# Graph attention on sorted edges: five selected tiles a chunk from float32 one-hots, and scan terms in PSUM

### What does this kernel compute?

```python
h = jnp.maximum(_layernorm(x), 0.0)                       # x: (12500, 32)
xl = einsum('ni,nio->no', h, hetero_w[node_type]) + hetero_b[node_type]
ete = lrelu(edge_type_emb[edge_type])                     # 400000 edges, sorted by dst
eae = lrelu(edge_attr @ edge_attr_w)                      # (400000, 16)
alpha = lrelu(concat([xl[dst], xl[src], ete, eae]) @ att_w)
alpha = exp(alpha - segment_max(alpha, dst)[dst])
alpha = alpha / (segment_sum(alpha, dst)[dst] + 1e-16)
msg = concat([xl[src], eae]) @ lin_w * alpha
out = x + segment_sum(msg, dst)
```

### What was edited?

Every chunk selects five tiles, and GpSimd gathers the other 20. The table is kept once, in float32, and a tile is selected with seven float32 products. Their one-hots are float32 as well; ScalarE makes them as relu(1 - |code - group|), for the chunk after next, into one of two sets of buffers that lie in buffers free at that time. The terms of the scan of sums move from SBUF into the PSUM banks of the attribute products, so these products wait for the scan of the chunk before, and the products of signs, which share a bank with them, come after all selections and wait for the scan of their own chunk. Lines that begin with # below name the engine.

```diff
-TS = (4, 3, 4, 3, 4)
-TS_BEFORE = (0, 4, 7, 11, 14)
-TS_ITER = sum(TS)
-TSM = max(TS)
-SEL = CHUNKS * TSM
+TS = 5
+SEL = CHUNKS * TS
...
-        parts = sb("parts", [P, 3, NG, VW * GN], bf16)
+        sel_table = sb("sel_table", [P, NG, VW * GN])
...
-        terms = in_node_buf(2 * TG * P + T * VW, [VW, T + 1])
...
-        sel_onehot = dst_f[:, 0:NG * TSM * P // 2].bitcast(bf16).rearrange("p (g e) -> p g e", g=NG)
+        sel_parts = [[(0, 5, hm_all[:, 0:5 * SW]), (5, NG, dst_f[:, U * SW // 2:U * SW // 2 + 2 * SW])],
+                     [(0, 4, h_flat[:, 0:4 * SW]), (4, NG, hi_f[:, SIGN_W:SIGN_W + 3 * SW])]]
...
+        terms = ps_msg[:].rearrange("p a b -> p (a b)")[:, 0:VW * (T + 1)].rearrange("p (f t) -> p f t", f=VW)
...
# GpSimd
-                    for t in range(T - TS[u]):
+                    for t in range(T - TS):
...
# ScalarE (the copies that split the table into three bf16 parts go as well)
+            def select_onehots(i, u, k):
+                c = i * U + u
+                act.wait_ge(code_in[u], (i + 1) * 16)
+                if not isinstance(c, int) or c > 1:
+                    act.wait_ge(sel_mm, count((c - 1) * TS))
+                for g in range(NG):
+                    last = nc.scalar.activation(sel_onehot(k, g), code_sb[u], ACT.Abs,
+                                                bias=minus_group[:, g:g + 1])
+                last.then_inc(sel_dist_ready, 1)
+                act.wait_ge(sel_dist_ready, c + 1)
+                for _, _, near in sel_parts[k]:
+                    last = nc.scalar.activation(near, near, ACT.Relu, bias=one[:, 0:1], scale=-1.0)
+                last.then_inc(sel_onehot_ready, 1)
...
                 last.then_inc(signs_ready, 1)
+                if not isinstance(c, int) or c + 2 < CHUNKS:
+                    select_onehots(i if u < U - 2 else i + 1, (u + 2) % U, k)
...
# TensorE
                 for g in range(NG):
-                    for k in range(3):
-                        last = nc.tensor.matmul(ps_sel[:, j % 2, 0:VW * GN], sel_onehot[:, g, j * P:(j + 1) * P],
-                                                parts[:, k, g, :], start=(g == 0 and k == 0),
-                                                stop=(g == NG - 1 and k == 2))
+                    last = nc.tensor.matmul(ps_sel[:, j % 2, 0:VW * GN],
+                                            sel_onehot(k, g)[:, j * P:(j + 1) * P], sel_table[:, g, :],
+                                            start=(g == 0), stop=(g == NG - 1))
...
-                pe.wait_ge(msg_added, count(c))
+                pe.wait_ge(sums_ready, count(c))
                 pe.wait_ge(signs_summed, count(c + 1))
...
                 if not final:
-                    select(*after, 1)
-                    select(*after, 2)
-
+                    select(*after, 1, 1 - k)
+                    select(*after, 2, 1 - k)
+
+                if not final:
+                    for j in range(3, TS):
+                        select(*after, j, 1 - k)
                 pe.wait_ge(signs_ready, c + 1)
-                pe.wait_ge(msg_added, count(c + 1))
+                pe.wait_ge(sums_ready, count(c + 1))
                 for t in range(BPC):
                     last = nc.tensor.matmul(ps_signs, sign_hi[:, t, :], sign_lo[:, t, :], start=(t == 0),
                                             stop=(t == BPC - 1))
                 last.then_inc(signs_mm, 1)
-                if not final:
-                    for j in range(3, TS[after[1]]):
-                        select(*after, j)
...
# VectorE
-            def select_onehots(u, tiles, ready):
-
-                for g in range(NG):
-                    last = v.tensor_scalar(sel_onehot[:, g, tiles], code_sb[u][:, tiles], part_group[:, g:g + 1],
-                                           None, ALU.is_equal)
-                last.then_inc(ready, 1)
...
                 v.tensor_tensor_scan(sums[:].rearrange("p f t -> p (f t)"), keep[:].rearrange("p f t -> p (f t)"),
-                                     terms.rearrange("p f t -> p (f t)"), 0.0, ALU.mult,
+                                     ps_msg[:].rearrange("p a b -> p (a b)")[:, 0:VW * (T + 1)], 0.0, ALU.mult,
                                      ALU.add).then_inc(sums_ready, 1)
                 if not final:
-                    for j in range(3, TS[after[1]]):
+                    for j in range(3, TS):
                         need(k_take, at)
                         take_product(*after, j)
                         k_take = take_sum(*after, j)
```

More of the change, by code:

```diff
@@ L66, in gnn_kernel @@
     score_dram = nc.dram_tensor("score_dram", (N_PAD,), fp32, kind="Internal").ap()
-    sel_code_dram = nc.dram_tensor("sel_code_dram", (CHUNKS, TSM * P), mybir.dt.float16, kind="Internal").ap()
+    sel_code_dram = nc.dram_tensor("sel_code_dram", (CHUNKS, TS * P), mybir.dt.float16, kind="Internal").ap()
     rows_dram = nc.dram_tensor("rows_dram", (N_EDGES + N_PAD * BLOCK, RW), fp32, kind="Internal").ap()
@@ L89, in gnn_kernel @@
         node_id = sb("node_id", [P, NPP])
-        part_group = sb("part_group", [P, NG])
+        minus_group = sb("minus_group", [P, NG])
+        one = sb("one", [P, 1])
         group_row = sb("group_row", [MB, N7])
@@ L106, in gnn_kernel @@
         type_score = sb("type_score", [P, N_EDGE_TYPES])
-        parts = sb("parts", [P, 3, NG, VW * GN], bf16)
-        x_sb = parts[:].rearrange("p k g m -> p (k g m)").bitcast(fp32)[:, 0:NPP * F_IN].rearrange(
-            "p (n f) -> p n f", f=F_IN)
+        sel_table = sb("sel_table", [P, NG, VW * GN])
+        x_sb = sel_table[:].rearrange("p g m -> p (g m)")[:, 0:NPP * F_IN].rearrange("p (n f) -> p n f", f=F_IN)
         h = sb("h", [P, NPP, F_IN])
@@ L124, in gnn_kernel @@
         tmask = sb("tmask", [P, NPP, N_NODE_TYPES])
-        hm = [sb(f"hm{k}", [P, N7, P]) for k in range(2)]
+        hm_all = sb("hm_all", [P, 4 * N7 * P])
+        hm = [hm_all[:, k * N7 * P:(k + 1) * N7 * P].rearrange("p (n m) -> p n m", m=P) for k in range(2)]
         hmask = [sb(f"hmask{k}", [P, MB]) for k in range(2)]
-        hmT = [sb(f"hmT{k}", [P, N7 * P]) for k in range(2)]
+        hmT = [hm_all[:, (2 + k) * N7 * P:(3 + k) * N7 * P] for k in range(2)]
         maskT = [sb(f"maskT{k}", [MB, P]) for k in range(2)]
@@ L173, in gnn_kernel, with sel_onehot @@
         sel_node = sb("sel_node", [P, SEL])
-        code_sb = [dst_f[:, (NG + u) * (TSM * P // 2):(NG + u + 1) * (TSM * P // 2)].bitcast(mybir.dt.float16)
-                   for u in range(U)]
-        sel_onehot = dst_f[:, 0:NG * TSM * P // 2].bitcast(bf16).rearrange("p (g e) -> p g e", g=NG)
-        sel_mask = sb("sel_mask", [P, TSM, GN])
-        sel_prod = h[:].rearrange("p n f -> p (n f)")[:, T * NPP:T * NPP + VW * GN].rearrange("p (f n) -> p f n", n=GN)
+        code_sb = [dst_f[:, u * (TS * P // 2):(u + 1) * (TS * P // 2)].bitcast(mybir.dt.float16) for u in range(U)]
+        SW = TS * P
+        h_flat = h[:].rearrange("p n f -> p (n f)")
+        SIGN_W = BPC * (P + NPP) // 2
+        sel_parts = [[(0, 5, hm_all[:, 0:5 * SW]), (5, NG, dst_f[:, U * SW // 2:U * SW // 2 + 2 * SW])],
+                     [(0, 4, h_flat[:, 0:4 * SW]), (4, NG, hi_f[:, SIGN_W:SIGN_W + 3 * SW])]]
+        def sel_onehot(k, g):
+            g0, _, words = sel_parts[k][0] if g < sel_parts[k][0][1] else sel_parts[k][1]
+            return words[:, (g - g0) * SW:(g - g0 + 1) * SW]
+        sel_mask = sb("sel_mask", [P, TS, GN])
+        sel_prod = h_flat[:, 4 * SW:4 * SW + VW * GN].rearrange("p (f n) -> p f n", n=GN)
         table_group = [table[:, g * GN:(g + 1) * GN, 0:VW].rearrange("p n f -> p f n") for g in range(NG)]
[L181 to L185, removed]
         last_in_buf = [(buf.rearrange("p (n j f) -> p n j f", j=BLOCK, f=RW), n) for buf, n in (
@@ L191, in gnn_kernel @@
         last_at = [sum(n for _, n in last_in_buf[0:k]) for k in range(len(last_in_buf) + 1)]
-        is_node = hm[0][:].rearrange("p a b -> p (a b)")[:, 0:NPP * (BLOCK + 1)].rearrange("p (n j) -> p n j", j=BLOCK + 1)
-        is_last = hm[1][:].rearrange("p a b -> p (a b)")[:, 0:NPP * BLOCK].rearrange("p (n j) -> p n j", j=BLOCK)
+        is_node = hm[0].rearrange("p a b -> p (a b)")[:, 0:NPP * (BLOCK + 1)].rearrange("p (n j) -> p n j", j=BLOCK + 1)
+        is_last = hm[1].rearrange("p a b -> p (a b)")[:, 0:NPP * BLOCK].rearrange("p (n j) -> p n j", j=BLOCK)
         no_rows = gath[0][:].rearrange("p a b -> p (a b)")[:, 0:NO_ROWS * RW].rearrange("p (n f) -> p n f", f=RW)
-        sel_tmp = [h[:].rearrange("p n f -> p (n f)")[:, k * 2 * SEL:(k + 1) * 2 * SEL] for k in range(3)]
+        sel_tmp = [hm_all[:, 0:2 * SEL], hm_all[:, 2 * SEL:4 * SEL], h_flat[:, 0:2 * SEL]]
         differ = sb("differ", [P, P], bf16)
@@ L236, in gnn_kernel @@
         ps_sel = ps_misc
-        ps_signs = ps_msg[:, 1, 2 * G * VW:2 * G * VW + NPP]
+        terms = ps_msg[:].rearrange("p a b -> p (a b)")[:, 0:VW * (T + 1)].rearrange("p (f t) -> p f t", f=VW)
```

(91 more changed lines are left out.)

### What does the profiler show before the change?

How to read it: one execution, slowest core, us unless ns; L and a number is a source line. 1 busy time by engine, 2 the same in 40 slices (tenths; PEclk the granted TensorE clock), 3 DMA queues, 4 the chain that set the end, 5 groups by cost and what they waited for, 6 DMA issues and landing times.

```text
span 4081.5 us, 64841 instructions
## 1 busy us (share of the span) xinstructions
PE 3077.0 (75%) x21563; PEld 1839.0 (45%) x21563; DVE 2536.4 (62%) x6672; ACT 878.4 (22%) x2080; POOL 3105.1 (76%) x2793
## 2 busy tenths in 40 slices
PE   4499887887788787887887887887887878878810
PEld 3255444444444444444444544444544544544410
DVE  5787566565665665665665665656656656656535
ACT  2032222221221221221221221222222222222100
POOL 0877777777777777777777777777777777777757
PEclk9699998998988998898898888988988988998955
DMA  5332222222222222222222222222322222222122
GB/s 181 103 91 75 61 67 69 61 73 63 61 76 60 61 76 60 62 74 60 68 69 60 71 65 60 75 61 60 76 60 60 76 60 65 71 61 71 31 60 72
DMA packets 187871, 284.25 MB, mean 70 GB/s; under 512 B 74956, under 2 KB 142782, under 8 KB 186752
## 3 DMA queue, kind: packets, MB, share of 16 engines
q1 hardware_dynamic: 72864, 159.20, 12.8%
q0 software_dynamic: 90368, 55.56, 9.9%
q10 hardware_dynamic: 24288, 64.79, 4.3%
HBM read 207.03 MB, written 72.29 MB: 68 GB/s over the span
## 4 chain that ended last, share of the span: by engine, by line
POOL 74%; issue 22%; PE 1%; DMA 1%; DVE 1%; SPq 0%; POOLq 0%; ACT 0%; ACTq 0%; DVEq 0%
POOL gath L481 72%; POOL hib L515 1%; PE ps_misc L645 1%; POOL hi_f L515 0%; POOL dst_f L515 0%; POOL node_buf L515 0%; DMA rlast_i<-row_last_in 0%; PE ps_misc L642 0%; DMA table_dram<-node_buf 0%; DMA tails<-rows_dram 0%; PE ps_attr L633 0%; DMA rows_dram<-rows 0%; DMA gath<-table_dram,meta 0%; SPq L386 0%; PE ps_pick L633 0%
## 5 line engine op out<-in xcount | busy, mean ns | idle before, releaser
L481 POOL DMA_INDIRECT gath<-table_dram,meta x2675 | 2994.8, 1120 | 908.0 <-issue 907.6
L678 PE MATMUL ps_misc<-parts,dst_f 128*128 128x462 bf16 x9450 | 2079.9, 381 | 50.8 <-DVE h L1042 42.3
L678 PEld LDWEIGHTS ps_misc<-parts,dst_f 128*128 128x128 bf16 x9450 | 947.5, 102 | 1072.8 <-issue 234.5
L1102 DVE TENSOR_TENSOR node_buf<-gath,ps_msg 128x495 f32<-128x495 f32 x125 | 83.8, 670 | 1123.1 <-DMA gath<-table_dram,meta 1123.1
L690 PE MATMUL ps_pick<-s_dst,onehot 122*128 122x128 bf16 x9375 | 641.3, 225 | 169.2 <-DVE dscore L1055 129.5
L690 PEld LDWEIGHTS ps_pick<-s_dst,onehot 122*128 122x128 bf16 x9375 | 571.3, 100 | 261.8 <-DVE dscore L1055 186.7
L1055 DVE TENSOR_REDUCE dscore<-ps_pick 128x4 f32<-128x512 f32 x875 | 531.0, 627 | 77.0 <-PE ps_pick L690 75.8
L575 ACT ACTIVATE wts<-args 128x50 f32<-128x50 f32 x125 | 30.7, 246 | 2416.0 <-DVE args L1126 2416.0
L734 PE MATMUL ps_msg<-hi_f 128*128 128x98 bf16 x625 | 61.9, 247 | 513.5 <-DVE node_buf L1104 513.3
L1021 DVE TENSOR_SCALAR dst_f<-dst_f,part_group 128x128 bf16<-128x128 f16 x1750 | 357.4, 281 | 0.9 <-DMA dst_f<-sel_code_dram 0.9
L1042 DVE TENSOR_TENSOR h<-ps_misc,sel_mask 128x462 f32<-128x462 f32 x450 | 286.2, 636 | 83.0 <-PE ps_misc L678 69.7
(11 more groups left out here) (230 smaller groups left out, 1353.2 us busy)
## 6 DMA issues: line engine op xcount, KB each, us to landing
hib<-digit_dram SPq DMA_DIRECT2D x125, 612.5 KB
rows_dram<-rows ACTq DMA_DIRECT2D x125, 437.5 KB, 5.4
gath<-table_dram,meta POOLq DMA_INDIRECT x2675
attr<-edge_attr_t_in SPq DMA_DIRECT2D x125, 200.0 KB
dst_f<-sel_code_dram SPq DMA_DIRECT2D x125, 128.0 KB
hib<-digit_dram SPq DMA_DIRECT2D x250, 50.0 KB
rows_dram<-gath ACTq DMA_DIRECT2D x1, 8575.0 KB, 45.6
hib<-digit_dram SPq DMA_DIRECT2D x250, 25.0 KB
```

The source lines that it names most:

```text
L481: nc.gpsimd.indirect_dma_start(gath[u][:, t, :], None, table_dram, bass.IndirectOffsetOnAxis(ap=meta_sb[u][:, t:t + 1], axis=0)).then_inc( ...
L678: last = nc.tensor.matmul(ps_sel[:, j % 2, 0:VW * GN], sel_onehot[:, g, j * P:(j + 1) * P], parts[:, k, g, :], start=(g == 0 and k == 0), ...
```

### How long did it take before?

| what | before |
|---|---|
| time, median of 3 runs | 4078.6 us (4075.95 to 4084.2) |
| the profiled execution's own time, and its span | 4083.27 us, 4081.5 us |
| TensorE products busy | 3077.0 us, 75% |
| VectorE busy | 2536.4 us, 62% |
| ScalarE busy | 878.4 us, 22% |
| GpSimd busy | 3105.1 us, 76% |
| chain that ended last | GpSimd 74%, issue 22% |
| mean granted clock of TensorE | 0.883 of full speed |

### What happened to the run time?

The edit cost 15.8% of the run time.

The changed kernel takes 4,726.3 us (median of 8 runs, 4,697.57 to 4,736.55) against 4,080.11 us for the kernel before: 1.158 times as long, 95% interval 1.1553 to 1.1598. The profiled execution took 4,694.76 us, its span is 4,692.9 us. Eight of the changed kernel's ten executions took 4,720.6 to 4,736.6 us and two, the profiled one among them, some 30 us less, so its trace lies some 32 us under the median.

A forecast was written before the change was run, and what follows sets the result against it. TensorE was to overtake GpSimd as the bound: 125 chunks x 35.6 us = 4,450 us, plus 179 us outside, minus a little for the dropped splitting, plus the first one-hots, gave 4,620 us, range 4,470 to 4,870 us.

The forecast's parts named there:

- Price of a float32 product: TensorE's selection: a float32 product of 462 columns was estimated at 0.785 us, scaled from products of fewer columns.
- TensorE's chunk: TensorE, one chunk of the loop: five selected tiles at 27.5 us and its other work together take 34.7 us.
- Clock: TensorE in the loop: once it no longer waits, it should keep the full granted clock, 1.00.
- Waits: TensorE in the loop: about 1 us a chunk was added for short waits on VectorE.
- The new wait for the scan: TensorE in each chunk: the scan ends before the last two selections do, so waiting for it should cost nothing.
- Time outside the loop: Outside the chunks: 179 us of the 4,081.5 us span, left beside the gathers and their issue on GpSimd.
- The pace of GpSimd: GpSimd, one chunk of the loop: the 20 gathers that remain take 29.2 us.
- The strongest case for the other side: TensorE's float32 product of 462 columns costs under 0.6 us, GpSimd stays the bound: 3,830 us; chance of faster 0.05.

### Why was the prediction right?

The forecast was 4,620 us, slower, with TensorE overtaking GpSimd. Measured were 4,726.3 us. The main cause is the price of float32 products: a selected tile costs 5.43 us as seven float32 products and 4.11 us as 21 bf16 products, and five float32 tiles make TensorE's chunk 34.46 us, where the kernel before went at 29.93 us. With three bf16 parts and bf16 one-hots put back and everything else of the change kept, the kernel took 3,901.0 us, so float32 costs 825 us and the rest of the change gains 186 us.

- **Price of a float32 product.** It was scaled by columns from float32 products of 165 and 320 columns to 0.785 us for 462 columns. It measured 5.43 / 7 = 0.776 us. Each product is recorded as two instructions, 0.388 us each, which at the granted clock of 1.00 (2.4 GHz) is two clocks for each of the 462 columns. A bf16 product of 462 columns took 4.11 / 21 = 0.196 us, so the float32 product costs 3.97 of them and replaces three. The Trainium skill, FP8 and Floating Point Precision, section TensorE Precision Notes, says that true float32 takes four passes through the array; the trace agrees, with a price of 3.97 bf16 products.
- **TensorE's chunk.** It was summed to 34.7 us from the trace of the kernel before and measured 34.46 us. The sum worked because products start back to back once TensorE is the bound: the parts add, with no idle time between them.
- **Clock.** The guess was that TensorE, no longer idle at the end of each chunk, would be granted full clock. The mean granted clock went from 0.883 to 0.971. From 240 to 4,500 us it was 1.00, with TensorE busy for 4,219.5 us of the 4,260 us.
- **Waits.** About 1 us a chunk was added for short waits on VectorE. There were none in an ordinary chunk; only the 11 turns of the loop cost something, 38.7 us or 0.31 us a chunk. The sum went by 35.6 us a chunk, 0.9 us over the 34.7 us; 34.46 us and the turns make 34.77 us, so the chunk with its waits was 0.83 us too dear, 104 us over 125 chunks.
- **The new wait for the scan.** It was called free. TensorE waited for it once, 6.2 us at the last chunk. With the terms and the old waits put back the kernel took 4,723.2 us, so the time shows no gain or loss from this part of the change while TensorE is the bound.
- **Time outside the loop.** It was set at 179 us, the span less the time of the gathers. This is the step that was mis-sized, for two reasons. The idle time that was counted with the gathers held one stretch of 93 us ahead of the first of them (in the trace of the kernel before: `96.51 1.56 POOL L481 DMA_INDIRECT gath<-table_dram,meta  x1 [92.97 <-issue]`). And the gathers start before TensorE's first chunk, so what lies outside GpSimd's work is not what lies outside TensorE's. In the changed kernel TensorE's first chunk starts at 199.4 us, and 167.5 us lie behind the last sign products: 367 us. The last chunk has no selection and takes 13.6 us, 21 us less than the others, which leaves the sum 167 us short. That the chunk was 104 us too dear hid more than half of this, and this part of the closeness is luck.
- **The pace of GpSimd.** The 29.2 us for 20 gathers did not matter, and was too high. Without the 93 us ahead of the first gather it is 28.5 us, and a gather fell from 1,120 to 978 ns in the mean, so 20 of them with their gaps of 0.3 us need about 25.6 us, an estimate. With four float32 tiles and 21 gathers TensorE was still the bound, at 29.03 us a chunk, and the kernel took 4,073.3 us, 0.996 of the kernel before.

The strongest case for the other side asked for a float32 product under 0.6 us; at 0.776 us it was out of reach. The trade that the change makes can win, but not at this price: with three bf16 products for each group, TensorE's chunk with five tiles takes 27.7 us and the kernel is 4.5% faster than before.

### What carries over to other kernels?

A float32 product costs nearly four bf16 products of the same columns (0.776 against 0.196 us for 462 columns), so replacing a sum of three bf16 parts by one float32 product adds a third to the time of these products (5.43 against 4.11 us a tile), though there are fewer of them. When work moves from the engine that is the bound to another one, first add up the other engine's chunk from start-to-start times at the clock that it will have when it no longer waits; here that sum was right within 0.3 us. The fixed part must be read for the engine that will be the bound, from its own first and last piece of work in the loop, not from the engine that is the bound today, and idle time ahead of an engine's first piece of work is not part of its pace.

### What was not expected of the hardware?

TensorE's clock ahead of the loop differed between executions. Windows of 20 us of the stage that makes the node table (busy us and instructions of TensorE, its weight loads, VectorE, ScalarE and GpSimd, then granted clock, DMA share and GB/s), first the changed kernel, then the kernel with the terms put back in SBUF, which has the same stage:

```profile
60.00:80.00 20.00, 18.99 (x146) 16.06 (x145) 10.46 (x26) 5.80 (x12) 0.00 (x0) 1.00 0.00 0
80.00:100.00 20.00, 10.18 (x76) 8.71 (x75) 3.80 (x12) 8.67 (x11) 1.10 (x1) 0.74 0.43 161
100.00:120.00 20.00, 0.00 (x0) 0.00 (x0) 14.63 (x9) 0.00 (x0) 17.37 (x8) 0.50 0.55 217
```

```profile
60.00:80.00 20.00, 20.00 (x83) 17.00 (x82) 5.69 (x13) 3.14 (x7) 0.00 (x0) 0.50 0.00 0
80.00:100.00 20.00, 20.00 (x84) 17.25 (x85) 5.69 (x13) 2.90 (x6) 0.00 (x0) 0.50 0.00 0
100.00:120.00 20.00, 20.00 (x81) 16.60 (x79) 4.33 (x11) 2.90 (x6) 0.00 (x0) 0.50 0.00 1
```

In the first the stage ran at 1.00, the 2.4 GHz level, and was over before 100 us. In the second it ran at 0.50, the 1.2 GHz level, with TensorE busy for 20.00 us of each 20 us, and went on past 100 us; TensorE's next product then came at 183.72 us instead of 152.29 us, 31.4 us later. The trace of the kernel with four float32 tiles shows the second picture, those of the kernel before and of the changed kernel with three bf16 parts put back the first. The mean granted clocks of the changed kernel's executions, 0.970 and 0.971 in two and 0.962 to 0.965 in eight, fit the same difference, but of the eight none has a trace. What decides it was not found.

The gathers became quicker by themselves, from 1,120 to 978 ns in the mean, though each moves the same data. Most of them did not change: between 250 and 3,500 us of the kernel before, 1,851 of 2,284 gathers took 945 ns in the mean, and 433 took over 1,100 ns, 1,858 ns in the mean. What VectorE did at that time shows in the timelines: first a scan of sums and a gather in the kernel before, then in the changed kernel with three bf16 parts put back.

```profile
2066.16 1.93 DVE L1148 TENSOR_TENSOR_SCAN sums<-keep,node_buf 128x858 f32<-128x858 f32 x1
2066.78 2.06 POOL L481 DMA_INDIRECT gath<-table_dram,meta  x1 [0.30 <-issue]
```

```profile
2042.13 1.92 DVE L1163 TENSOR_TENSOR_SCAN sums<-keep,ps_msg 128x858 f32<-128x858 f32 x1
2043.14 0.95 POOL L491 DMA_INDIRECT gath<-table_dram,meta  x1 [0.30 <-issue]
```

In the kernel before, where the scan reads its terms from SBUF, all 108 gathers that began during such a scan took 2,053 to 2,077 ns. With the terms in PSUM none was slowed: with three bf16 parts put back 153 gathers began during a scan and took 940 to 956 ns, with four float32 tiles a chunk 163 took 940 to 953 ns (all counts from 250 to 3,500 us). In the changed kernel with the terms put back in SBUF only 3 began during a scan, and they took 2,063 to 2,070 ns. So with the terms in PSUM the scan does not hold up the gathers, a gain that the time does not show while TensorE is the bound. It is not all of the gain: the 108 gathers account for 121 us of the 395 us that the slow ones took beyond 945 ns each. VectorE's one-hots for the selection, which went to ScalarE, are another part: the 183 gathers that began during one took 1,498 ns in the mean. No run put these one-hots back alone, so their share stays open.
